# One more late head placing moved from the sync queue to ScalarE, and a residual moved behind the last rotation

## The edit

Of the eight placings of groups 2 and 3 sync issues two where it issued three, and ScalarE six where it issued five, in every half. In the second half of every chunk from the second on, VectorE does both last groups of the rotation before `residual(c - 1, 0)` where the residual came first. Nothing else changes, the total number of transfers and operations among it.

```diff
@@ place(c, hf, first), sync
                     for h in range(4):
                         for x in range(2):
-                            if g == 2 and 2 * h + x > 2:
+                            if g == 2 and 2 * h + x > 1:
                                 continue
@@ place_last(c, hf), ScalarE
                 for h in (1, 2, 3):
                     for x in range(2):
-                        if 2 * h + x < 3:
+                        if 2 * h + x < 2:
                             continue
@@ chunk(c, first, last), VectorE
                 rope(c, 1, (1,), False)
                 normalise(c, 0, False)
+                rope(c, 1, (2, 3), False)
                 residual(c - 1, 0, first)
-                rope(c, 1, (2, 3), False)
```

## What the kernel has to compute

```
x = x + attn(cond(x, itok_B_0_15, weights), ...)     # x: 128 x 32 x 512, float32
x = x + ffn(cond2(x, itok_B_0_23, ...), ...)

def attn(h):                                          # 32 heads
    q = (rmsnorm(h @ w_qa, g_qa) @ w_qb)              # per head: 128 plain + 64 rotary features
    kv = h @ w_kva                                    # 64 latent + 64 rotary features
    q_rope = q_rope * cos + rotate_half(q_rope) * sin # "the rotation"
    k_rope = k_rope * cos + rotate_half(k_rope) * sin
    scores = einsum('bhqd,bhkd->bhqk', query, key) * 192 ** -0.5
    out = einsum('bhqk,bhkd->bhqd', softmax(scores), v)
    return out @ w_o
```

## The kernel as it stood

| | |
|---|---|
| time, median of 3 | 1077.98 us |
| profiled execution | 1076.29 us, span 1074.5 us |
| TensorE busy | 1049.5 us (98%) |
| VectorE busy | 702.1 us (65%) |
| ScalarE busy | 417.1 us (39%) |
| GpSimd busy | 249.8 us (23%) |
| granted TensorE clock, mean | 0.994 |
| one chunk, 446.40 to 493.90 us | 47.50 us, TensorE busy 47.28 |

### Its profile

How to read it: one execution, slowest core, us unless ns; L and a number is a source line. 1 busy time by engine, 2 the same in 40 slices (tenths; PEclk the granted TensorE clock), 3 DMA queues, 4 the chain that set the end, 5 groups by cost and what they waited for, 6 DMA issues and landing times.

```text
span 1074.5 us, 23739 instructions
## 1 busy us (share of the span) xinstructions
PE 1049.5 (98%) x7824; PEld 874.1 (81%) x7824; DVE 702.1 (65%) x1126; ACT 417.1 (39%) x748; POOL 249.8 (23%) x398
## 2 busy tenths in 40 slices
PE   9999978999999999999999999999999999999998
PEld 7888867888888888888888888888888877777776
DVE  5666766777676666767666676767566775545554
ACT  5666642323333333333333333333233233344442
POOL 3333243111222111122221111222111224022220
PEclk9999989999999999999999999999999999999999
DMA  8877342131313233131323323132322344366664
GB/s 314 287 261 272 112 104 81 49 94 50 90 50 103 71 93 100 49 90 49 95 63 110 90 59 90 49 90 57 108 80 78 87 114 143 116 182 177 180 186 136
DMA packets 80185, 123.84 MB, mean 115 GB/s; under 512 B 24093, under 2 KB 39970, under 8 KB 77970
## 3 DMA queue, kind: packets, MB, share of 16 engines
q1 hardware_dynamic: 61810, 94.22, 29.3%
q10 hardware_dynamic: 17792, 28.72, 9.6%
q0 software_dynamic: 544, 0.41, 0.1%
HBM read 64.57 MB, written 25.17 MB: 84 GB/s over the span
## 4 chain that ended last, share of the span: by engine, by line
PE 70%; SPq 9%; DVE 6%; POOL 5%; issue 4%; DMA 4%; ACT 1%; ACTq 0%; POOLq 0%; DVEq 0%
PE o_ps L1120 8%; SPq L967 8%; PE o_ps L1121 8%; PE o_ps L1124 8%; PE s_ps L1089 5%; POOL rot L1350 5%; DMA heads<-rot 3%; PE bank L1073 3%; PE bank L1072 3%; PE bank L1071 3%; PE bank L1070 3%; PE bank L1069 3%; PE s_ps L618 3%; PE s_ps L620 2%; PE s_ps L619 2%
## 5 line engine op out<-in xcount | busy, mean ns | idle before, releaser
L1350 POOL TENSOR_TENSOR rot<-rot_a,rot_b 128x512 f32<-128x512 f32 x96 | 151.7, 1581 | 588.0 <-DVE rot_b L1431 581.4
L1120 PE MATMUL o_ps<-n_hi,c_hi 128*128 128x512 f32 x512 | 205.3, 401 | 1.3 <-ACT c_hi L1287 1.3
L1121 PE MATMUL o_ps<-n_lo,c_hi 128*128 128x512 f32 x512 | 201.3, 393 | 0.0
L1475 DVE TENSOR_TENSOR c_lo<-bank,c_hi 128x1024 fp32r<-128x1024 f32 x64 | 78.4, 1225 | 154.7 <-ACT c_hi L1287 154.7
L1069 PE MATMUL bank<-q_split,w_hi 128*128 128x256 f32 x512 | 145.4, 284 | 0.1
L1072 PE MATMUL bank<-q_split,w 128*128 128x256 f32 x512 | 144.9, 283 | 0.0
L1071 PE MATMUL bank<-q_split,w_hi 128*128 128x256 f32 x512 | 144.9, 283 | 0.0
L1070 PE MATMUL bank<-q_split,w_lo 128*128 128x256 f32 x512 | 144.9, 283 | 0.0
L1073 PE MATMUL bank<-q_split,w 128*128 128x256 f32 x512 | 144.9, 283 | 0.0
L1124 PE MATMUL o_ps<-n_hi,c_lo 128*128 128x512 f32 x512 | 131.3, 389 | 0.0
L1261 ACT ACTIVATE heads<-bank 64x512 f32<-64x512 f32 x128 | 75.8, 592 | 130.9 <-PE bank L1073 123.2
(11 more groups left out here) (172 smaller groups left out, 1807.0 us busy)
## 6 DMA issues: line engine op xcount, KB each, us to landing
heads<-rot SPq DMA_DIRECT2D x352, 64.0 KB, 2.0
heads<-rot ACTq DMA_DIRECT2D x160, 64.0 KB, 2.1
up<-in_up_rows SPq DMA_DIRECT2D x8, 1024.0 KB, 4.9
wo<-in_wo_rows SPq DMA_DIRECT2D x8, 1024.0 KB, 7.4
x_res<-in_x SPq DMA_DIRECT2D x16, 512.0 KB, 4.0
s_x<-x_out SPq DMA_DIRECT2D x16, 512.0 KB, 3.1
out<-heads ACTq DMA_DIRECT2D x32, 256.0 KB, 3.7
x_in<-in_x_cols SPq DMA_DIRECT2D x15, 512.0 KB, 7.0
```

The costliest lines, as they stand in the source:

```text
L1120: pe.matmul(o_ps[:, tl, :], c_hi[:, j, toks], w["n_hi"][:, n, :], start=(n == 0), stop=False)
L1121: pe.matmul(o_ps[:, tl, :], c_hi[:, j, toks], w["n_lo"][:, n, :], start=False, stop=False)
L1350: nc.gpsimd.tensor_tensor(rot[:, :, g, :], rot_a[g % 2][:, :, :], rot_b[g % 2][:, :, :], ALU.add).then_inc(rope_added, 1)
L1475: nc.vector.tensor_tensor(view(c_lo), weighed[:, :, tl, :, :], view(c_hi).bitcast(F32), ALU.subtract).then_inc(c_lo_done, 1)
```

## A guess before measuring

TensorE was taken to bound attention's loop; at most 3.3 us gained in second halves and at most 3.0 us lost in first halves nearly cancel, net about -0.8 us, giving 1077.2 us, range 1075.0 to 1079.4.

## On the chip

Run time went up by 2.0%.

The kernel after takes 1098.42 us, median of 6 runs (1096.77 to 1105.06), where the kernel before takes 1078.18 us, median of 6. The ratio is 1.0201 with a 95% interval from 1.0169 to 1.0232: slower by 20 us, far outside the forecast range of 1075.0 to 1079.4 us.

A forecast was written before the change was run, and what follows sets the result against it.

The forecast's parts named there:

- the loop is bound by TensorE, and that the scores wait for placings: Attention's loop: TensorE busy nearly all of a chunk's 47.5 us, its scores waiting about 0.2 us for placings, in second halves.
- the wait moves to ScalarE's sixth placing in the first half: First half of each chunk: sixth placing lands at 424.8, scores began 424.54; 0.2 us new wait, at most 3.0 us.
- the second half loses its 0.22 us of wait: Second half of each chunk: sync's and ScalarE's placings end earlier, so the wait goes, gaining at most 3.3 us.
- the later residual costs nothing: Second half of each chunk: TensorE needs the residual only behind the scores, over 4 us later, so moving it is free.
- The way to the other side that was named: Both halves: ScalarE's sixth transfer lands later, 0.3 us in the first, no gain in the second; about 1081 us.

## Afterwards

### Why the prediction was wrong

**What cost the time.** The main cause is a collision between transfers in the first half of each chunk. With one placing less to issue, the sync engine comes 0.6 us earlier to its 512 KB store and 512 KB load; with one more, ScalarE's last placing goes out 0.6 us later, and now 0.07 us behind the store (429.78 against 429.71 us). That placing lands after 3.44 us in place of 2.1, TensorE's scores wait 1.59 us for it, and nothing later in the chunk gives this back: from these scores to those of the next first half the kernel after takes 49.11 us (433.26 to 482.37), where a chunk took 47.50 us before. Over the span the wait of the scores for placings grew from 6.1 to 26.8 us, 20.7 us, and the kernel from 1078.18 to 1098.42 us, 20.2 us. With the same placings but store and load issued some 5 us behind the last of them, the kernel took 1079.93 us and that placing landed in 2.01 us: this shows the cause, as nothing changed but when the two large transfers go out. With six placings on ScalarE in the second half only, where no large transfer follows, it took 1076.01 us.

**That the loop is bound by TensorE, and that the scores wait for placings: right.** TensorE's busy time stayed (1049.5 and 1050.6 us), and 20.7 of the 21.7 us that the profiled span grew by are waits of the scores for placings.

**That the wait moves to ScalarE's sixth placing in the first half: right in place, wrong in size by about eight times.** The prediction put 0.2 us of wait there, from a landing 2.08 us after the issue; 1.59 us was measured. The lateness of the issue was right; with the large transfers out of the way it costs 0.15 us. The step that failed is the landing time: 2.08 us was read from the second half of a chunk, where sync issues nothing large behind its placings, and carried over to the first half, where the very next instructions of sync are two transfers of eight times the size. The landing there is 3.44 us. The warning stood in the trace of before: the store was issued at 423.27 us and the load at 423.89. With one issue less sync reaches the store 0.6 us sooner, at about 422.65, just when the prediction has the sixth placing go out (422.7). The sum compared the sixth placing with TensorE alone, and not with what sync does next.

**That the second half loses its 0.22 us of wait: less than half of it came.** Between 300 and 900 us the second halves waited 2.0 us together before and 1.2 us after, 0.15 to 0.19 us in seven of them. The six issues were reckoned at 0.62 us each, so that the sixth begins 3.10 us after the first; it began 3.41 us after it (402.52 to 405.93). The gain was put down to both edits together; the residual alone takes the wait away (1075.45 us, ratio 0.9974 with 0.9957 to 0.9991, and no wait for placings listed between 300 and 900 us). Moving one placing adds nothing: with the residual moved and the placing moved in the second half alone the kernel took 1076.01 us.

**That the later residual costs nothing: right.** The placings alone, with the residual in its old place, took 1105.95 us, 7.5 us more than with both edits, so the residual's move gained time beside the loss and did not cause it.

**The way to the other side that was named, 0.3 us a chunk and 1081 us in all,** was the right mechanism, a sixth transfer that lands later than reckoned, but without a reason for it and so with a price too small by five times; a step to the other side of a 512 KB transfer was not among the cases, and the range of 1075.0 to 1079.4 us left no room for it.

The Trainium skill, page "DMA: Bandwidth & Descriptors", section "Issuing engines are not separate DMA queues", says that transfers started by different engines run on the same 16 DMA engines and interleave with each other. The runs agree that the engines are shared: a placing issued by ScalarE landed 1.0 to 1.7 us later (3.04 to 3.67 us against 2.01) behind a 512 KB transfer issued by sync. They interleaved coarsely, though: with the store alone in front, the queue of ScalarE moved no packet from 430.9 to 431.8 us while that of sync moved 180. The same section says that issuing from several engines saves only the issuing time, which is usually small beside the transfer; here an issue takes 0.6 us where a placing lands in 2.0, and the scores wait for all sixteen of a half, so the division of the issues does matter; the order in which the two queues' transfers went out mattered more, by the 18.5 us between 1098.42 and 1079.93 us.

### What to carry to other kernels

Before an issue is moved from one queue to another, read what the first queue issues next: it will come sooner by one issue, the moved one later by one, and a small transfer that was ahead of a large one may fall behind it. The landing time of a transfer depends on the moment and not on its size alone: take it from the stretch in which it will stand. Large transfers that nobody waits for soon can go behind those that the bounding engine waits for, which here brought back 18.5 of the 20 us. When two edits come together, price them apart: here the residual's move gained 0.3% alone (1075.45 us, the shortest time of all that were measured), and the placing's move cost over 2%.

### What the runs showed of the hardware

A 64 KB transfer between partitions of the core's memory, issued right behind a 512 KB one of the other queue, landed 3.04 us after its issue behind a store to the chip's main memory and 3.67 us behind a load from it, against 2.01 us with neither. Behind the load it landed 0.6 us later than behind the store, although both move the same bytes; with the store in front and the load 0.55 us behind the placing, it was 3.44 us. Why the load does more was not tried, and the load also stood further ahead of the placing (0.16 us against 0.06).

Where the store alone stands in front, the placing is held before its first packet moves. The packets of each queue in a stretch show it (packets, MB, share; q1 is sync's queue and q10 that of ScalarE). With both large transfers moved away, the placing was issued at 424.45 us and all its 48 packets moved between 425.6 and 426.3:

```profile
q10 hardware_dynamic: 48, 0.07, 38.4%
```

With the store alone in front it was issued at 429.72 us. From 430.9 to 431.8 us only sync's queue moved, and the 48 packets of the placing came between 431.9 and 432.8:

```profile
q1 hardware_dynamic: 180, 0.37, 105.0%
...
q10 hardware_dynamic: 48, 0.07, 21.2%
q1 hardware_dynamic: 38, 0.05, 14.6%
```

So the small transfer stood still while most of the large one's 0.5 MB went by. In the kernel after, the DMA engines were busy 0.84 of the time from 429.8 to 433.2 us, against 0.54 while the sixth placing was on its way with the two large transfers moved.

Sync's eleven issues took 7.22 us in a second half of the kernel before and 6.89 us with the residual moved, with the same transfers; such a difference of 0.33 us is larger than the wait of 0.22 us that the second half had. ScalarE's issues began 3.83 us after sync's first in the one and 3.23 us after it in the other. That how two engines' issues fall beside each other sets the difference is likely, but was not shown.
